# Sending one PSUM tile of a grouped edge update off before the other one's transposes

## The chip, the cores and the metric

The kernel runs on one core of one Trainium2 chip (trn2). The metric is the time on the device in microseconds, the whole program in one launch. Five engines work side by side and meet only through semaphores: TensorE (PE, with its weight loads shown as PEld), VectorE (DVE), ScalarE (ACT), GpSimd (POOL) and SyncE (SP), which issues DMAs.

## The reference

Two graph layers over 6250 nodes of 128 features and 206250 directed edges (100000 drawn pairs in both directions and one loop a node). The part that the change touches is the edge update between the two convolutions of the first layer:

```python
row, col = (edge_index[0], edge_index[1])
e_in = jnp.concatenate([x[row], x[col]], axis=-1)
ef = jax.nn.relu(e_in @ ei_w1 + ei_b1) @ ei_w2 + ei_b2
...
cat = jnp.concatenate([out1[row], out1[col], ef], axis=-1)
ef = _layernorm(ef + (jax.nn.relu(cat @ eu_w1 + eu_b1) @ eu_w2 + eu_b2), lne_g, lne_b)
ew = jax.nn.sigmoid(ef @ ew_w + ew_b)[:, 0]
```

For each edge two hidden vectors are needed: one of 64 features, `relu(e_in @ ei_w1 + ei_b1)`, called t here, and one of 128 features, `relu(cat @ eu_w1 + eu_b1)`, called u. The second needs the first, since `ef` is part of `cat`.

## The kernel before

Products of nodes with the weights are made once per node and stored as tables in memory, so an edge only adds a row of the source's table to a row of the destination's. Edges are sorted by destination. They are worked on in groups of 512 (4 tiles of 128); 4 groups make a step, and there are 404 groups in 101 steps. GpSimd gathers 4 times 128 rows of the source table for each group (`gather_rows`, L756). The destination's rows come from a window of 32 consecutive rows, which SyncE loads (L784 and L787); a one-hot matrix of 32 x 512, made by VectorE (`hotT_of`, L831), picks the right one for each edge in a matmul.

`edge_round(update)` is run twice in the program. Only the second run, with `update` true, has the functions `t_of`, `u_of` and the form of `z_of` that matter here. For one group, TensorE does this:

- `t_of`: four transposes (L958) put the 64 t features of the gathered rows into a PSUM tile `pt`; four more (L963) put the 128 u features into `pu`; a matmul (L968) with 32 rows of weights and 512 columns adds the destination's part onto `pt` and raises the semaphore `s_t` (in the lists `t_done`).
- `z_of`: eight matmuls (L985, L986; each of two instructions) turn the finished hidden vectors into 65 columns a tile in `pz`, and raise `s_z`.
- `u_of`: one matmul (L975) adds the destination's part and the contribution of t onto `pu` and raises `s_u`.

ScalarE answers in `relus`: when `s_t` is up it writes relu of `pt` to SBUF (L1085, raising `s_relu`, in the lists `t_relu_done`), and when `s_u` is up relu of `pu` (L1088, raising `s_urelu`, `u_relu_done`). VectorE takes `pz` (`take_z`, L842 and L843).

The order is written out by hand in TensorE's `step`: for group i it runs `t_of(i + 1)`, `z_of(i)`, `u_of(i + 1)`, so that ScalarE's two relus lie beside other TensorE work. `u_of(i + 1)` waits for the relu of t of its group; `z_of(i)` waits for the relu of u of its own. There are two buffers each of `pt`, `pu` and `pz`. After four groups `degree_of` (L1000) runs 32 small matmuls for the step before. GpSimd may overwrite a buffer of gathered rows only when `s_u` of the group that last used it is up, and SyncE stores the kept rows and loads the next windows by the same semaphore. `done(i)` is the semaphore's value once group i is through.

Of the kernel before, what the change touches and what calls it, by code (L numbers as in the profile page):

```python
# [16 lines left out]
def build(nc, x, src, dst, W1, b1, W2, b2, ln1_g, ln1_b, ln2_g, ln2_b, ei_w1, ei_b1, ei_w2, ei_b2,  # L17
          eu_w1, eu_b1, eu_w2, eu_b2, lne_g, lne_b, ew_w, ew_b, L1_W, L1_b, out):

    P = 128  # L20
# [6 lines left out]
    SUB = 4  # L27
# [24 lines left out]
    ED = ei_w2.shape[0]  # L52
    WE = ED + WIN
    PR = ED + D
# [4 lines left out]
    def done(i):  # L59

        return i + 1 + CREDIT

    ctx = ExitStack()
    with ctx:
# [116 lines left out]
        ident = sb("ident", [P, P])  # L181
# [39 lines left out]
        pu = [pb("pu0"), pb("pu1")]  # L221
# [17 lines left out]
        s_urelu = sem("u_relu_done")  # L239
# [532 lines left out]
        def edge_round(update):  # L772
            width = PR if update else ED
            rows = rows_again if update else rows_first
# [4 lines left out]
            with nc.Block() as block:  # L779
# [170 lines left out]
                def _(pe):  # L950
                    def t_of(it, par, k, u):

                        i = it * U + u
                        pe.wait_ge(s_relu, done(i - 2))
                        pe.wait_ge(s_gat[par][u], 16 * SUB * (k + 1))
                        pe.nop(nofuse=True)
                        for j in range(SUB):
                            nc.tensor.matmul(pt[u % 2][0:ED, j * P:(j + 1) * P], rows[:, par, u, j, 0:ED],  # L958
                                             ident[:, :], start=(j == 0), stop=False, is_transpose=True,
                                             skip_group_check=True)  # L960
                        pe.wait_ge(s_urelu, done(i - 2))
                        for j in range(SUB):
                            nc.tensor.matmul(pu[u % 2][:, j * P:(j + 1) * P], rows[:, par, u, j, ED:PR],  # L963
                                             ident[:, :], start=(j == 0), stop=False, is_transpose=True,
                                             skip_group_check=True)
                        pe.wait_ge(s_hotT, done(i))
                        pe.nop(nofuse=True)
                        nc.tensor.matmul(pt[u % 2][0:ED, :], win[ED:WE, par, u, 0:ED], tT[ED:WE, u, :],  # L968
                                         start=False, stop=True, skip_group_check=True).then_inc(s_t, 1)

                    def u_of(it, par, u):

                        i = it * U + u
                        pe.wait_ge(s_relu, done(i))
                        nc.tensor.matmul(pu[u % 2][:, :], win[0:WE, par, u, ED:PR], tT[0:WE, u, :],  # L975
                                         start=False, stop=True, skip_group_check=True).then_inc(s_u, 1)
# [40 lines left out]
                    def step(it, par, k, first, last):  # L1017
                        for u in range(U):
                            if not update:
                                q_of(it, par, k, u)  # L1020
                            elif u < U - 1:
                                t_of(it, par, k, u + 1)
                                z_of(it, u)
                                u_of(it, par, u + 1)
                            elif not last:
                                t_of(it + 1, 1 - par, k + par, 0)
                                z_of(it, u)
                                u_of(it + 1, 1 - par, 0)
                            else:
                                z_of(it, u)  # L1030
                        if not first:
                            for u in range(U):
                                degree_of(it - 1, u)
                    for s_ in (s_z, s_sum) + ((s_t, s_u) if update else ()):
                        pe.sem_inc(s_, CREDIT)
                    if update:
                        t_of(0, 0, 0, 0)
                        u_of(0, 0, 0)
# [1120 lines left out]
```

## Time and profile before

| | us |
|---|---|
| median of 3 runs | 8648.66 |
| lowest and highest | 8634.5, 8673.5 |
| the profiled execution | 8648.66 |
| its span, first to last instruction | 8646.9 |
| TensorE busy | 5889.4 (68%) |
| GpSimd busy | 3621.6 (42%) |
| VectorE busy | 3505.6 (41%) |
| ScalarE busy | 2858.8 (33%) |

The profiled execution has the time of the median run. The slices of the page are 216 us wide; the second run of `edge_round` is the stretch from about 3600 to 6820 us. The share of TensorE's clock is given as a part of full speed, 1.0 being 2.4 GHz and 0.5 being 1.2 GHz; a value between them is a mixture over a stretch.

### The profile page before, as it was taken

How to read it: one execution, taken by the hardware profiler on the slowest of the kernel's cores; microseconds unless marked ns; L12 is line 12 of the kernel's file. 1: busy time of each engine (PE TensorE's matmuls, PEld its weight loads, DVE VectorE, ACT ScalarE, POOL GpSimd, SP SyncE). 2: the span in 40 equal slices, each digit the busy share in tenths (PEclk: the TensorE clock that was granted, in tenths of full speed). 3: DMA queues.
4: the chain of work that ended last, by engine and by line, in shares of the span. 5: the costliest groups of instructions: out<-in, count | busy, mean ns of one | idle time of the engine just before them, and what ended most of it. 6: DMA issues, size and time to landing. Idle time of an engine off the chain costs nothing. (4 is left out here: it accounts for less than half of the span.)

```text
span 8646.9 us, 183238 instructions
## 1 busy us (share of the span) xinstructions
PE 5889.4 (68%) x47480; PEld 4509.3 (52%) x47480; DVE 3505.6 (41%) x16670; ACT 2858.8 (33%) x5414; POOL 3621.6 (42%) x5139
## 2 busy tenths in 40 slices
PE   2333333333333788588888888888888587779997
PEld 2333333333333577355555555555555376568886
DVE  3222222222222788322222222222222388878886
ACT  2112211221121555222222222222222255466664
POOL 2555555555554111354444544444544111312222
PEclk6555555555555666677777777777777667689998
DMA  4444444444443577444444444444444377400000
GB/s 119 112 111 111 113 110 112 111 113 111 109 111 102 180 221 213 113 134 122 124 125 125 131 124 124 128 126 127 132 123 126 87 222 219 155 12 0 0 0 30
DMA packets 899031, 1009.00 MB, mean 117 GB/s; under 512 B 158221, under 2 KB 689268, under 8 KB 898521
## 3 DMA queue, kind: packets, MB, share of 16 engines
q1 hardware_dynamic: 740522, 583.23, 23.0%
q0 software_dynamic: 155136, 423.83, 18.5%
q10 hardware_dynamic: 3296, 1.04, 0.1%
q8 instruction: 34, 0.56, 0.0%
q14 instruction: 43, 0.35, 0.0%
HBM read 767.92 MB, written 239.70 MB: 117 GB/s over the span
## 5 line engine op out<-in xcount | busy, mean ns | idle before, releaser
L756 POOL DMA_INDIRECT counts<-tab_pr,idx x1616 | 1547.0, 957 | 1622.4 <-PE pu L975 1089.4
L756 POOL DMA_INDIRECT counts<-tab_p,idx x1616 | 1537.9, 952 | 1075.6 <-issue 454.0
L1013 PE MATMUL pz<-tmpb,pieces 32*128 32x64 f32 x3232 | 790.1, 396 | 1435.6 <-issue 1400.3
L1013 PEld LDWEIGHTS pz<-tmpb,pieces 32*128 32x128 f32 x3232 | 746.5, 317 | 1472.9 <-issue 1456.5
L842 DVE BATCH_NORM_STATS2 st<-pz 128x6 f32<-128x64 f32 x1616 | 252.8, 219 | 2193.0 <-PE pz L986 1335.4
L848 DVE TENSOR_TENSOR pieces<-counts,pz 128x256 f32<-128x256 f32 x404 | 169.4, 419 | 1986.6 <-remote 1278.6
L1062 ACT ACTIVATE pieces<-pieces 32x512 f32<-32x512 f32 x404 | 252.9, 626 | 2067.4 <-remote 1286.7
L975 PE MATMUL pu<-pieces,tmpb 96*128 96x512 f32 x808 | 627.4, 869 | 318.0 <-ACT pieces L1085 247.6
L985 PEld LDWEIGHTS pz<-wz,pieces 96*128 96x128 f32 x3232 | 580.7, 224 | 437.1 <-issue 393.5
L985 PE MATMUL pz<-wz,pieces 96*128 96x65 f32 x3232 | 743.2, 317 | 23.5 <-ACT pieces L1088 23.1
L986 PE MATMUL pz<-wv,pieces 128*128 128x65 f32 x3232 | 722.3, 310 | 0.0
L1388 PE MATMUL pz<-counts,pieces 128*128 128x286 bf16 x4557 | 682.5, 284 | 0.1
L1088 ACT ACTIVATE pieces<-pu,eub 128x512 f32<-128x512 f32 x404 | 277.9, 688 | 1208.9 <-PE pu L975 913.2
L1331 POOL TENSOR_TENSOR acc<-acc,pieces 128x32 f32 x808 | 199.8, 247 | 1131.2 <-issue 1027.7
L1000 PE MATMUL pd<-pieces,wts 128*2 128x32 f32 x6464 | 399.3, 232 | 370.3 <-DVE acc L901 215.3
L1085 ACT ACTIVATE pieces<-pt 64x512 f32<-64x512 f32 x404 | 238.8, 591 | 1176.4 <-remote 565.4
L1000 PEld LDWEIGHTS pd<-pieces,wts 128*2 128x2 f32 x6464 | 363.2, 100 | 505.9 <-issue 364.4
L986 PEld LDWEIGHTS pz<-wv,pieces 128*128 128x128 f32 x3232 | 587.1, 226 | 0.1
L1363 DVE TENSOR_SCALAR pieces<-cell_ids,tmpb 128x540 bf16<-128x540 f16 x1612 | 571.8, 355 | 0.0
L968 PE MATMUL pt<-pieces,tmpb 32*64 32x512 f32 x808 | 533.3, 744 | 1.8 <-issue 1.7
L1452 POOL TENSOR_TENSOR acc<-acc,staged_sums 128x11 f32 x806 | 187.8, 233 | 788.0 <-issue 686.4
L1388 PEld LDWEIGHTS pz<-counts,pieces 128*128 128x128 bf16 x4557 | 442.0, 97 | 101.4 <-ACT counts L1415 0.4
(303 smaller groups left out, 9965.3 us busy)
## 6 DMA issues: line engine op xcount, KB each, us to landing
kept_d<-counts SPq DMA_DIRECT2D x808, 256.0 KB
counts<-kept_d SPq DMA_DIRECT2D x808, 256.0 KB
pieces<-rel_d SPq DMA_DIRECT2D x808, 64.0 KB
counts<-srcp_d SPq DMA_DIRECT2D x808, 64.0 KB
counts<-tab_p,idx POOLq DMA_INDIRECT x1616
counts<-tab_pr,idx POOLq DMA_INDIRECT x1616
tmpb<-tab_qs SPq DMA_DIRECT2D x404, 24.0 KB
tmpb<-tab_q SPq DMA_DIRECT2D x404, 8.0 KB
```

The source lines that it names most:

```text
L756: pool.indirect_dma_start(out=rows[:, par, u, j, 0:width], out_offset=None, in_=table, in_offset=bass.IndirectOffsetOnAxis(ap=idx[:, par, ...
L842: nc.vector.bn_stats(st16[:, u * SUB + j, :], z[:, j, 0:ED])
L968: nc.tensor.matmul(pt[u % 2][0:ED, :], win[ED:WE, par, u, 0:ED], tT[ED:WE, u, :], start=False, stop=True, skip_group_check=True).then_inc( ...
L975: nc.tensor.matmul(pu[u % 2][:, :], win[0:WE, par, u, ED:PR], tT[0:WE, u, :], start=False, stop=True, skip_group_check=True).then_inc(s_u, 1)
L985: nc.tensor.matmul(o, tT[0:WE, u, j * P:(j + 1) * P], wz[0:WE, :], start=True, stop=False)
L986: last = nc.tensor.matmul(o, uT[:, u % 2, j * P:(j + 1) * P], wv[:, :], start=False, stop=True)
L1000: last = nc.tensor.matmul(pd[u % 2][0:2, u // 2 * WIN:(u // 2 + 1) * WIN], wts[:, u, j, :], hot[:, :, u * SUB + j], start=(j == 0), stop=( ...
L1013: last = nc.tensor.matmul(pz[u % 2][:, j * ED:(j + 1) * ED], tT[ED:WE, u, j * P:(j + 1) * P], win[ED:WE, par, u, 0:ED], start=True, stop=True)
L1062: nc.scalar.activation(tT[ED:WE, u, :], apart, ACT.Relu, bias=1.0, scale=-1.0).then_inc(s_hotT, 1)
L1088: nc.scalar.activation(uT[:, u % 2, :], pu[u % 2][:, :], ACT.Relu, bias=eub1[:, 0:1]).then_inc(s_urelu, 1)
L1363: last = nc.vector.tensor_scalar(hit_c[:, g % 2, j, :], cell_ids[:, :], code[:, ds(i * 2 + j, 1)], None, ALU.is_equal)
L1388: last = nc.tensor.matmul(pz[par][:, 0:CN], h3[:, k, t, :], counts[:, par, t, :], start=(t == 0 and k == 0), stop=(t == NT - 1 and k == 2))
```

## The change

In `t_of` the four transposes into `pu`, with the wait on `s_urelu` ahead of them, are moved behind the matmul that finishes `pt`. `t_of` is only called with `update` true, so the added `if update` has no effect. Nothing is added or dropped.

```diff
                             nc.tensor.matmul(pt[u % 2][0:ED, j * P:(j + 1) * P], rows[:, par, u, j, 0:ED],
                                              ident[:, :], start=(j == 0), stop=False, is_transpose=True,
                                              skip_group_check=True)
-                        pe.wait_ge(s_urelu, done(i - 2))
-                        for j in range(SUB):
-                            nc.tensor.matmul(pu[u % 2][:, j * P:(j + 1) * P], rows[:, par, u, j, ED:PR],
-                                             ident[:, :], start=(j == 0), stop=False, is_transpose=True,
-                                             skip_group_check=True)
                         pe.wait_ge(s_hotT, done(i))
                         pe.nop(nofuse=True)
                         nc.tensor.matmul(pt[u % 2][0:ED, :], win[ED:WE, par, u, 0:ED], tT[ED:WE, u, :],
                                          start=False, stop=True, skip_group_check=True).then_inc(s_t, 1)
+                        if update:
+                            pe.wait_ge(s_urelu, done(i - 2))
+                            for j in range(SUB):
+                                nc.tensor.matmul(pu[u % 2][:, j * P:(j + 1) * P], rows[:, par, u, j, ED:PR],
+                                                 ident[:, :], start=(j == 0), stop=False, is_transpose=True,
+                                                 skip_group_check=True)
```

TensorE, in the second run of `edge_round`, from the end of one `u_of` through `t_of`, `z_of` (only its first pair is shown) to the next. Before:

```order
L975 MATMUL pu<-pieces,tmpb 128x512 [waits t_relu_done]
L958 MATMUL pt<-ident,counts 64x128 [waits t_relu_done,rows_in1_3]
L958 MATMUL pt<-ident,counts 64x128 x3
L963 MATMUL pu<-ident,counts 128x128 [waits u_relu_done]
L963 MATMUL pu<-ident,counts 128x128 x3
L968 MATMUL pt<-pieces,tmpb 64x512 [waits hotT_ready]
L985 MATMUL pz<-wz,pieces 128x65 [waits z_copied,u_relu_done]
L986 MATMUL pz<-wv,pieces 128x65
```

and after, where the lines below the change have moved down by one (L963 is now the finishing matmul, L968 the transposes into `pu`, L976 `u_of`, L986 and L987 `z_of`):

```order
L976 MATMUL pu<-pieces,tmpb 128x512 [waits t_relu_done]
L958 MATMUL pt<-ident,counts 64x128 [waits t_relu_done,rows_in1_3]
L958 MATMUL pt<-ident,counts 64x128 x3
L963 MATMUL pt<-pieces,tmpb 64x512 [waits hotT_ready]
L968 MATMUL pu<-ident,counts 128x128 [waits u_relu_done]
L968 MATMUL pu<-ident,counts 128x128 x3
L986 MATMUL pz<-wz,pieces 128x65 [waits z_copied,u_relu_done]
L987 MATMUL pz<-wv,pieces 128x65
```

The finishing matmul now stands ahead of four transposes that it stood behind, and its wait for the one-hot matrix comes four transposes earlier; `z_of` follows the transposes where it followed the finishing matmul.

## Rows read from the trace of the kernel before

**Rows 1.** The page: the profiled span, then TensorE's work and clock by slice.
```profile
span 8646.9 us, 183238 instructions
PE   2333333333333788588888888888888587779997
PEclk6555555555555666677777777777777667689998
```
**Rows 2.** Busy time by stage; columns us, engines' busy time, granted clock, DMA share, GB/s.
```profile
200.00:2860.00 2660.00, 978.59 (x6481) 921.86 (x6482) 642.01 (x1861) 542.51 (x909) 1515.37 (x1670) 0.50 0.40 109
3600.00:6820.00 3220.00, 2776.08 (x14506) 1823.03 (x14506) 768.07 (x3836) 835.66 (x1210) 1548.73 (x1696) 0.74 0.46 125
```
**Rows 3.** Groups by line from 3600 to 6820 us: busy, mean ns; idle before.
```profile
L975 PE MATMUL pu<-pieces,tmpb 96*128 96x512 f32 x806 | 625.3, 868 | 317.3 <-ACT pieces L1085 247.6 <-issue 69.6
L968 PE MATMUL pt<-pieces,tmpb 32*64 32x512 f32 x804 | 530.2, 744 | 1.8 <-issue 1.7
L958 PE MATMUL pt<-ident,counts 128*64 128x128 f32 x1608 | 351.5, 357 | 12.8 <-issue 12.5
L963 PE MATMUL pu<-ident,counts 128*128 128x128 f32 x1608 | 343.1, 352 | 8.5 <-issue 8.5
```
**Rows 4.** The longest waits of the same stretch: us in total, times, longest.
```profile
ACT pieces L1085 <- remote: 565.4, 121, 14.9
PE pu L975 <- ACT pieces L1085: 247.6, 96, 4.8
PE pd L1000 <- DVE acc L901: 77.1, 37, 5.2
```
**Rows 5.** Timeline of one group at full clock: start us, length us, engine, line.
```profile
5025.06 0.48 DVE L831 TENSOR_SCALAR pieces<-pieces,iota_col 32x512 f32<-32x512 f32 x1 [0.15 <-DVE zl L882]
5029.93 1.08 PE L975 MATMUL pu<-pieces,tmpb 96*128 96x512 f32 x2
5030.85 0.60 PE L958 MATMUL pt<-ident,counts 128*64 128x128 f32 x4
5031.05 0.69 ACT L1088 ACTIVATE pieces<-pu,eub 128x512 f32<-128x512 f32 x1 [2.25 <-issue]
5031.28 0.60 PE L963 MATMUL pu<-ident,counts 128*128 128x128 f32 x4
5031.81 1.07 PE L968 MATMUL pt<-pieces,tmpb 32*64 32x512 f32 x2
5032.81 0.44 PE L985 MATMUL pz<-wz,pieces 96*128 96x65 f32 x2
5033.08 0.39 PE L986 MATMUL pz<-wv,pieces 128*128 128x65 f32 x2
5033.31 0.39 PE L985 MATMUL pz<-wz,pieces 96*128 96x65 f32 x2
5034.42 0.39 PE L986 MATMUL pz<-wv,pieces 128*128 128x65 f32 x2
5037.99 0.59 ACT L1085 ACTIVATE pieces<-pt 64x512 f32<-64x512 f32 x1 [6.25 <-remote]
5038.07 0.62 DVE L842 BATCH_NORM_STATS2 st<-pz 128x6 f32<-128x64 f32 x4 [6.18 <-remote]
```
**Rows 6.** Timeline at full clock, another step's same place.
```profile
4998.15 1.07 PE L968 MATMUL pt<-pieces,tmpb 32*64 32x512 f32 x2
4999.93 0.59 ACT L1085 ACTIVATE pieces<-pt 64x512 f32<-64x512 f32 x1 [1.86 <-PE pt L968]
5000.98 1.08 PE L975 MATMUL pu<-pieces,tmpb 96*128 96x512 f32 x2
5005.90 0.63 DVE L842 BATCH_NORM_STATS2 st<-pz 128x6 f32<-128x64 f32 x4 [7.92 <-remote]
5005.95 0.69 ACT L1088 ACTIVATE pieces<-pu,eub 128x512 f32<-128x512 f32 x1 [5.42 <-remote]
```
**Rows 7.** Timeline at half clock.
```profile
5050.74 1.06 PE L963 MATMUL pu<-ident,counts 128*128 128x128 f32 x4
5051.73 1.97 PE L968 MATMUL pt<-pieces,tmpb 32*64 32x512 f32 x2
5053.63 0.69 PE L985 MATMUL pz<-wz,pieces 96*128 96x65 f32 x2
5053.74 0.59 ACT L1085 ACTIVATE pieces<-pt 64x512 f32<-64x512 f32 x1 [2.91 <-PE pt L968]
```
**Rows 8.** Timeline, the row behind the relu of rows 5.
```profile
5038.63 1.22 PE L975 MATMUL pu<-pieces,tmpb 96*128 96x512 f32 x1 [3.82 <-ACT pieces L1085]
```

## The prediction

> **What bounds the kernel now.** I read the page first, then busy time by stage, then the groups by line of the stage with the change, then its waits, and last the timeline of single groups. The page shows TensorE at 8 tenths and a clock of about 7 tenths through the slices from the 17th to the 31st, and at 3 tenths in the first third of the program [rows 1]. By stage, the changed code runs only from 3600 to 6820 us: there TensorE is busy for 2776 of 3220 us, the next engine, GpSimd, for 1549, at a granted clock of 0.74 [rows 2]. The first run of the edge work (200 to 2860 us, clock 0.50) doesn't call the changed function. So TensorE bounds the stage, through its own work and through what idle time it has left, 444 us by these numbers.
>
> The waits tell who owns that idle time. The largest on TensorE is `u_of` (L975) waiting for ScalarE's relu of t (L1085): 247.6 us in 96 waits, 2.58 us each; next comes `degree_of` with 77.1 us in 37 waits [rows 4]. The other lines of `t_of` wait for next to nothing: 12.8, 8.5 and 1.8 us over all 404 groups [rows 3]. The change can therefore earn little but a part of these 247.6 us.
>
> At half clock the relu of t is in time: the finishing matmul runs from 5051.73 to 5053.70, the relu starts at 5053.74 and takes 0.59 us, beside a `z_of` that lasts longer than that [rows 7]. The waits come at full clock. In the shown group the finishing matmul ends at 5031.81 + 1.07 = 5032.88, `z_of` at 5034.42 + 0.39 = 5034.81, but the relu starts only at 5037.99, and VectorE, which waits for `z_of`, at 5038.07 [rows 5]; `u_of` starts at 5038.63, 3.82 us of idle time later [rows 8]. Both readers start together, long after the matmuls that they wait for: signals of TensorE were held back as a body, and ScalarE was not the slow one. The waits of the relu put down to no local releaser are 565 us in 121 [rows 4]. The same place of another step differs a little [rows 6]: there the relu started at 4999.93, 0.71 us behind its matmul (4999.22), so that `u_of` ran at 5000.98 without a wait, and it was the two later signals, of `z_of` and `u_of`, that came only at 5005.9. A signal sent before the hold begins gets through.
>
> **The change part by part.** It removes and adds no instruction. It moves four transposes of each of 404 groups from ahead of the finishing matmul to behind it.
>
> Time on TensorE: the four transposes into `pu` take 0.53 us from their start to that of the finishing matmul (5031.28 to 5031.81), against 0.43 us for the four into `pt` (5030.85 to 5031.28), so 0.10 us of it is the step from 128 rows of weights to 32 [rows 5]. Leaving the 32-row form costs again: the finishing matmul takes 1.00 us to `z_of`'s start against 0.92 us for the equal columns of L975 (5029.93 to 5030.85), and `z_of`'s first pair is 0.27 us long where a later one is 0.23 [rows 5]. The price of going in and out is about 0.10 + 0.08 + 0.04 = 0.22 us a group. In the new order there is still one way in, from the `pt` transposes, and one way out, now into the `pu` transposes. I take 0 for the difference. Its bounds: once more the way in costs 404 x 0.10 = 40 us at full clock, and at half clock (0.99 us from L963 to L968 [rows 7], against two times 0.43, so 0.13) 404 x 0.13 = 53 us; once less gives the same with the other sign.
>
> The Trainium skill ("TensorE: Matmul & The Clock Gate", Part 3) says that a weight load is pulled ahead of a running matmul where the row groups differ. The rows show the finishing matmul entering 0.10 us late behind transposes that use all row groups, which agrees. By that rule the load of the first `pu` transpose, which uses all four row groups, can't run beside the finishing matmul, just as `z_of`'s first load couldn't, and the sum would stay where it is.
>
> The signal `s_t`: it comes earlier by the four transposes, 0.53 us at full clock and 0.99 us at half clock (5050.74 to 5051.73) [rows 5, 7]. At half clock nothing waited for it, so it is worth 0 there; `z_of` hides the relu, and would also hide it if it came later by all of the 0.99.
>
> At full clock it is worth something where the hold of the signals begins in just these 0.53 us. In rows 5 the relu of u started at 5031.05, at once behind its matmul (5031.01), so the hold began between that and 5032.88, in 1.87 us. If it begins anywhere in them alike, 0.53 / 1.87 = 28% of the 96 waits are avoided. 28% of 247.6 us is 70 us. Bounds: 0, if the hold always begins earlier than the new end of the matmul or what is saved is lost at the next signal; all 247.6 us, if it always begins within the last 0.53 us. Each escaped wait is taken at its full 2.58 us: behind it `u_of` and the next transposes can run under the hold, as L975 does at 5000.98 [rows 6]. Since idle time at full clock is what goes, I take no second gain from the clock.
>
> Waits moved: the wait for the one-hot matrix comes 0.53 us earlier. It was written at 5025.06 + 0.48 = 5025.54 and is used at 5031.81 [rows 5], so 5.7 us of slack are left after the move. The wait for the relu of u two groups back was already met when `z_of` of that group ran, so it holds nothing in either place. `z_of` still waits for the relu of u of its own group: that ends at 5031.74 and `z_of` starts at 5032.81, 1.07 us later [rows 5]; neither moves, since the same instructions lie between them. Behind `s_u`, GpSimd's gathers and SyncE's transfers start earlier by as much as `u_of` does; the DMA share of the stage is 0.46 [rows 2], so I charge nothing.
>
> The sum against the profiled execution: 8648.7 - 70 = about 8579 us, I say 8580. That execution (span 8646.9, 1.8 us around it) has just the median's time of 8648.66, so no correction follows. The three runs before lie between 8634.5 and 8673.5; less than 0.5%, 43 us, can't be told from no change.
>
> **The rivals.**
>
> *Nothing is gained.* The hold begins ahead of both places, for instance with the transposes into `pt`, or an escaped wait comes back at `z_of` or at `degree_of`, since the step that escaped still stood until 5005.9 [rows 6]. For it: both kinds of hold end in the same way, with all signals at once. Against it: in that step the next `u_of` was done by then. Time: 8648.7 less 0 to 40, about 8640.
>
> *Most of the waits go.* If the hold is brought on during the last part of `t_of`, the signal now leaves ahead of it nearly every time. 8648.7 - 247.6 = 8401 us at the most, 8450 with a fifth of the waits left. Against it: some of the 96 waits are only as long as a short delay, and a step that escapes at the relu of t can still be held at its end [rows 6].
>
> *Slower.* TensorE changes its form once more. Ahead of the finishing matmul 64 columns of weights are in place and behind it 128 are wanted; if the way out into transposes costs a whole exposed load more than that into `z_of`, and `z_of` keeps its own first load exposed, each group pays 0.13 us or more at half clock: 53 us, and twice that if both ends pay. For it: 404 groups pay it at both clocks, while the gain is only had at full clock. Against it: `z_of` would follow 128-row transposes, as L963 follows L958 now, without a gap. It decides from 0.28 us a group on, where 404 x 0.28 = 113 us outweigh the 70 us and 43 more. Time: 8648.7 + 53 = 8702 with no gain beside it.
>
> **How the numbers follow.** Some of the waits avoided, 8580: 0.42. Most of them, 8450: 0.10. Nothing gained: 0.31. Slower: 0.17. A few hundredths of the first and of the last case lie within 0.5% of no change (0.02 and 0.01), so faster by over 0.5% gets 0.50, within it 0.34, slower 0.16. The likeliest case alone, with 12% to 50% of the waits avoided, spans 8525 to 8620. The range for 8 in 10 is 8450 to 8700: down to most of the waits, up to one more change of form.
>
> **What would show it.** Right: the wait of `u_of` for the relu of t falls from 247.6 us to about 178, in about 70 waits, and TensorE's busy time in the stage is as before within 1%; the transposes into `pu` take 0.43 to 0.55 us as four at full clock. The time from the start of the `pt` transposes to `z_of`'s first matmul stays at 1.96 us at full clock (5030.85 to 5032.81). Wrong: that time grows by over 0.1 us (slower), or the wait of L976 stays above 230 us (nothing gained), or it falls and `degree_of` or `z_of` shows what it lost. What would overturn the argument as a whole is a granted clock in the stage away from 0.74 by more than 0.02, since the order of one group then matters less than what share of groups runs at full clock.

## The result and the profile after

The changed kernel takes 8998.51 us (median of 4 runs, 8951.02 to 9049.85) against 8661.08 us (8634.5 to 8674.61) for the kernel before on the same chip: a ratio of 1.039, 95% interval 1.035 to 1.043. It is slower. The forecast was 8580, and its range ended at 8700.

The page of the profiled execution of after (8939.39 us), the rows that answer to [rows 1]:

```profile
span 8937.6 us, 183238 instructions
...
PE 6507.8 (73%) x47480; PEld 4885.6 (55%) x47480; DVE 3498.7 (39%) x16670; ACT 2857.0 (32%) x5414; POOL 3605.2 (40%) x5139
...
PE   3333333333334886899999999999999768769997
...
PEclk6555555555555666556555565555665666689998
```

Through the slices of the stage TensorE is now at 9 tenths, not 8, and the granted clock at 5 and 6 tenths, not 7. The same by stretch (columns: stretch in us, its length, busy time and instructions of PE, PEld, DVE, ACT and POOL, granted clock, DMA share, GB/s) of after; the first stretch is the stage with the change, the second the first run of the edge work:

```profile
3600.00:7110.00 3510.00, 3370.23 (x14500) 2177.67 (x14498) 760.57 (x3834) 833.00 (x1209) 1536.52 (x1696) 0.58 0.43 115
200.00:2860.00 2660.00, 979.89 (x6475) 924.54 (x6476) 644.71 (x1865) 542.86 (x910) 1513.73 (x1672) 0.50 0.41 109
```

Against [rows 2] the stage has grown from 3220 to 3510 us, by 290, and that is the whole difference of the two profiled executions (the medians lie 337 us apart, since the profiled one of after is a fast one): outside it 8646.9 - 3220 = 5426.9 us stood before and 8937.6 - 3510 = 5427.6 now. Inside, TensorE's idle time fell from 444 to 140 us, by 304. Its busy time grew from 2776 to 3370 us, by 594, with the same instructions. The granted clock fell from 0.74 to 0.58.

The groups that answer to [rows 3] and the waits that answer to [rows 4], both of after from 3600 to 7110 us:

```profile
L976 PE MATMUL pu<-pieces,tmpb 96*128 96x512 f32 x804 | 730.4, 1007 | 78.6 <-issue 46.1 <-ACT pieces L1086 32.5
...
L963 PE MATMUL pt<-pieces,tmpb 32*64 32x512 f32 x804 | 689.9, 953 | 1.6 <-issue 1.6
...
L968 PE MATMUL pu<-ident,counts 128*128 128x128 f32 x1608 | 396.0, 392 | 0.8 <-issue 0.8
L958 PE MATMUL pt<-ident,counts 128*64 128x128 f32 x1604 | 381.3, 385 | 2.2 <-issue 2.2
```

```profile
PE pz L986 <- ACT pieces L1089: 49.3, 16, 24.9
...
PE pu L976 <- ACT pieces L1086: 32.5, 29, 4.6
PE pd L1001 <- DVE acc L901: 4.9, 4, 3.1
...
ACT pieces L1086 <- remote: 318.0, 76, 5.6
```

The idle time ahead of `u_of` (L976) fell from 317.3 to 78.6 us, its wait for the relu of t from 247.6 us in 96 waits to 32.5 in 29, and that of `degree_of` from 77.1 to 4.9; only the wait of `z_of` for the relu of u grew, from 23.1 to 49.3. So the waits that the forecast spoke of did go, and more of them than it said. But the matmuls of `t_of`, `u_of` and `z_of` got longer: `u_of` took 730.4 us against 625.3 for the same work. Those of `degree_of` did not (199.2 us against 199.7).

### The profile page after: what moved, and what is told of

Read it like the earlier page. It is cut to its first block and busy times, and to the rows that moved or that the text cites. A ratio compares the mean times of both kernels' runs of the same rounds, so it can differ in the third digit from the quotient of the medians.

```text
span 8937.6 us, 183238 instructions
## 1 busy us (share of the span) xinstructions
PE 6507.8 (73%) x47480; PEld 4885.6 (55%) x47480; DVE 3498.7 (39%) x16670; ACT 2857.0 (32%) x5414; POOL 3605.2 (40%) x5139
## 5 line engine op out<-in xcount | busy, mean ns | idle before, releaser
L986 PE MATMUL pz<-wz,pieces 96*128 96x65 f32 x3232 | 882.0, 370 | 49.3 <-ACT pieces L1089 49.3
L987 PE MATMUL pz<-wv,pieces 128*128 128x65 f32 x3232 | 916.6, 380 | 0.0
L986 PEld LDWEIGHTS pz<-wz,pieces 96*128 96x128 f32 x3232 | 780.3, 296 | 53.8 <-ACT pieces L1089 53.8
L976 PE MATMUL pu<-pieces,tmpb 96*128 96x512 f32 x808 | 734.4, 1008 | 79.9 <-issue 47.4
L987 PEld LDWEIGHTS pz<-wv,pieces 128*128 128x128 f32 x3232 | 780.6, 296 | 0.0
L963 PE MATMUL pt<-pieces,tmpb 32*64 32x512 f32 x808 | 693.9, 953 | 1.6 <-issue 1.6
L968 PEld LDWEIGHTS pu<-ident,counts 128*128 128x128 f32 x1616 | 255.1, 195 | 560.8 <-issue 530.3
```

Source lines behind the costliest of these rows:

```text
L986: nc.tensor.matmul(o, tT[0:WE, u, j * P:(j + 1) * P], wz[0:WE, :], start=True, stop=False)
L987: last = nc.tensor.matmul(o, uT[:, u % 2, j * P:(j + 1) * P], wv[:, :], start=False, stop=True)
```

## The experiments

The question is why the granted clock fell, since that is where the 594 us are. One theory is that TensorE comes back to full clock behind an unbroken run of `u_of` and the eight transposes, which the change cuts in two with the 32-row matmul of `pt`; the rivals are the earlier signal itself, which could set ScalarE and then GpSimd off at a worse time, and some cost of the new order whatever the clock does. Chips differ (the kernel before took 8555 to 8689 us on those used), so every comparison goes by the ratio to the kernel before on the same chip.

**The new order without the early signal.** The last of the transposes into `pu` raises `s_t`, in place of the finishing matmul (against the changed kernel).

```diff
-                                         start=False, stop=True, skip_group_check=True).then_inc(s_t, 1)
-                        if update:
-                            pe.wait_ge(s_urelu, done(i - 2))
-                            for j in range(SUB):
-                                nc.tensor.matmul(pu[u % 2][:, j * P:(j + 1) * P], rows[:, par, u, j, ED:PR],
-                                                 ident[:, :], start=(j == 0), stop=False, is_transpose=True,
-                                                 skip_group_check=True)
+                                         start=False, stop=True, skip_group_check=True)
+                        pe.wait_ge(s_urelu, done(i - 2))
+                        for j in range(SUB):
+                            last = nc.tensor.matmul(pu[u % 2][:, j * P:(j + 1) * P], rows[:, par, u, j, ED:PR],
+                                             ident[:, :], start=(j == 0), stop=False, is_transpose=True,
+                                             skip_group_check=True)
+                        last.then_inc(s_t, 1)
```

> The changed order (transposes into pt, finishing matmul, transposes into pu, z_of, u_of), but the signal s_t is raised by the last transpose into pu, where the order of before had it in time. Theory A, the clock: the unbroken run u_of, pt transposes, pu transposes is what preceded the rises to full clock, and the change cuts it; then this kernel is as slow as the changed one, about 8990 us, with a granted clock near 0.62. Theory B, the signal: the early relu and what it sets off (ScalarE, gathers, stores) disturbs the rest; then this kernel is back near 8660 us and 0.68. Theory C, the price of form: the way in and out of 32-row weights costs more in the new order; then about 8990 us too, but with each group longer at the same clock.

Measured: 9076.05 us against 8662.14, a ratio of 1.048 (1.043 to 1.053). The stage took 3640 us at this row:

```profile
3600.00:7240.00 3640.00, 3466.59 (x14481) 2230.69 (x14479) 759.73 (x3831) 835.96 (x1209) 1533.36 (x1692) 0.57 0.41 111
```

The clock is as low as in after without the early signal, and the time is higher. The early signal isn't what costs; the order is. A price of form would give the same time, but the group times at equal clock, further down, leave no room for it. `u_of` waited 141.5 us in 62 waits for the relu of t.

Both kernels were run again, side by side on another chip, to size the signal:

> The changed kernel once more, beside the two others of this comparison on one chip. All theories: 1.035 to 1.043 of the time before, as measured first.

> The changed order with the old time of the signal, in more rounds: the distance to the changed kernel is what the early signal alone is worth once the clock is lost. The forecast's term for it was 70 us with the old clock; in single rounds the distance was 1.0475 to 1.0391, some 73 us. If the early signal is worth the same at either clock: 0.8% more than the changed kernel. If it is only worth something at full clock, of which there is little left: no more than 0.3%.

Measured: 8829.55 us (1.031, 1.025 to 1.037) with the early signal and 8919.04 (1.040, 1.035 to 1.045) without, against 8567.38; the stage's clock 0.60 and 0.58, the wait for the relu of t 10.0 us in 5 and 66.7 in 44. The kernel with the early signal is 89.5 us faster in this order on this chip, and 9076.05 - 8998.51 = 77.5 us by the first round. The intervals of the ratios touch or overlap (1.035 to 1.043 and 1.043 to 1.053; 1.025 to 1.037 and 1.035 to 1.045), so it is a likely size, not a certain one. The stages of the second pair, with the signal early and late:

```profile
3600.00:6970.00 3370.00, 3257.57 (x14440) 2103.68 (x14438) 758.00 (x3813) 826.26 (x1205) 1522.09 (x1674) 0.60 0.43 118
```

```profile
3600.00:7115.00 3515.00, 3402.93 (x14446) 2195.36 (x14444) 758.70 (x3820) 834.23 (x1207) 1514.59 (x1675) 0.58 0.42 114
```

TensorE's idle time is 112 us in both. The wait for the relu of t is 57 us shorter with the early signal, but `z_of` waits 53.3 us for the relu of u in place of 2.6; what differs is busy time, under a clock of 0.60 against 0.58.

**Another order that keeps the run whole: the `pu` transposes ahead of the `pt` transposes.**

```diff
+                        pe.wait_ge(s_urelu, done(i - 2))
                         for j in range(SUB):
-                            nc.tensor.matmul(pt[u % 2][0:ED, j * P:(j + 1) * P], rows[:, par, u, j, 0:ED],
+                            nc.tensor.matmul(pu[u % 2][:, j * P:(j + 1) * P], rows[:, par, u, j, ED:PR],
...
-                        pe.wait_ge(s_urelu, done(i - 2))
                         for j in range(SUB):
-                            nc.tensor.matmul(pu[u % 2][:, j * P:(j + 1) * P], rows[:, par, u, j, ED:PR],
+                            nc.tensor.matmul(pt[u % 2][0:ED, j * P:(j + 1) * P], rows[:, par, u, j, 0:ED],
```

> The transposes into pu come ahead of those into pt, and the finishing matmul behind both: the run u_of and eight transposes is unbroken as in the kernel before, and s_t has its old time. Theory A: as before, 8640 to 8690 us, clock 0.68. Theory B: as before too. Theory C: as before within 20 us, since the forms follow each other in the same way.

Measured: 8661.48 us against 8662.14, 1.001 (0.999 to 1.003), a granted clock of 0.75 and 270.4 us of waits for the relu of t. Moving these instructions costs nothing by itself; the eight transposes stand together behind `u_of`, and the clock is that of before.

**Both at once: the `pu` transposes moved to just ahead of the `u_of` that they belong to.** The signal of t leaves as early as in after, and the transposes into `pu`, `u_of` and those into `pt` follow each other with no 32-row matmul between them.

```diff
     def t_of(it, par, u):
...
-                        pe.wait_ge(s_urelu, done(i - 2))
-                        for j in range(SUB):
-                            nc.tensor.matmul(pu[u % 2][:, j * P:(j + 1) * P], rows[:, par, u, j, ED:PR],
-                                             ident[:, :], start=(j == 0), stop=False, is_transpose=True,
-                                             skip_group_check=True)
...
     def u_of(it, par, u):
...
+                        pe.wait_ge(s_urelu, done(i - 2))
+                        for j in range(SUB):
+                            nc.tensor.matmul(pu[u % 2][:, j * P:(j + 1) * P], rows[:, par, u, j, ED:PR],
+                                             ident[:, :], start=(j == 0), stop=False, is_transpose=True,
+                                             skip_group_check=True)
                         pe.wait_ge(s_relu, done(i))
```

> The transposes into pu go all the way to u_of, behind z_of: pt transposes, finishing matmul, z_of, pu transposes, u_of. The signal s_t is as early as in the changed kernel, but pu transposes, u_of and the next group's pt transposes are one unbroken run of the old length. Theory A: the clock is back near 0.68 and the waits for the relu of t stay away, so 8660 us or less, down to about 8500. Theory B: the early relu does the harm, so about 8990 us. Theory C: the finishing matmul is next to z_of again, as before, so no loss from form; near 8660.

Measured: 8391.2 us (8324.57 to 8432.36) against 8662.14, 0.970 (0.966 to 0.974). It is the fastest version that computes everything. Its stage row, and its waits of TensorE in that stretch:

```profile
3600.00:6480.00 2880.00, 2556.44 (x14455) 1685.96 (x14456) 761.25 (x3822) 823.38 (x1207) 1555.38 (x1692) 0.78 0.51 140
```

```profile
PE pz L985 <- ACT pieces L1088: 159.1, 62, 28.4
PE pu L975 <- ACT pieces L1085: 89.7, 42, 4.8
```

The time is below the 8500 that was expected at the best, and this execution (8324.57 us) is the fastest of the four. The clock is 0.78, and the wait for the relu of t is 89.7 us against 247.6. `z_of` now waits 159.1 us for the relu of u, where it waited 23.1 us before. Idle time in the stage is 2880 - 2556 = 324 us against 444, and busy time 2556 against 2776 us.

**Work added at either side.** A second block of `pu` transposes, whose output is written over, goes into each group: in `filler_before` the order is pt, pu, finishing matmul, pu; in `filler_behind` it is pt, finishing matmul, pu, pu. Both issue the same instructions. `filler_before` against the kernel before:

```diff
                                          start=False, stop=True, skip_group_check=True).then_inc(s_t, 1)
+                        if update:
+                            pe.wait_ge(s_urelu, done(i - 2))
+                            for j in range(SUB):
+                                nc.tensor.matmul(pu[u % 2][:, j * P:(j + 1) * P], rows[:, par, u, j, ED:PR],
+                                                 ident[:, :], start=(j == 0), stop=False, is_transpose=True,
+                                                 skip_group_check=True)
```

> The changed kernel with four more transposes into pu, of which the result is overwritten, between the pt transposes and the finishing matmul: 4 x 404 transposes of extra work, and the run u_of and eight transposes is whole again. At half clock the extra work is 404 x 0.86 = 347 us, at full clock 404 x 0.43 = 174 us. Theory A: the clock comes back to 0.68 or more, and the time is about 8660 + 175 to 260 = 8830 to 8920 us, below the changed kernel in spite of more work. Theories B and C: the extra work is added to the changed kernel's time, 9170 to 9340 us.

> The changed kernel with the same four extra transposes into pu as in the run with the filler ahead, but placed behind the finishing matmul, beside the real ones, so the run of u_of and the pt transposes stays cut. Theory A (the clock rises after an unbroken run of u_of and eight transposes): clock near 0.62 and 8990 plus 404 x 0.86 = 347 at half clock, about 9300 us, 400 us more than with the same work ahead (8907). Rival A2 (any more transposes lift the clock, wherever they stand, as their share of TensorE's time grows): near 8907.

> The filler behind the finishing matmul in more rounds, beside the changed kernel. Theory A (the place decides): at least 2% above the 1.028 of the same filler ahead. Rival A2 (more transposes anywhere do the same): within 1% of it.

Measured: 1.028 (1.022 to 1.034) with the whole run kept; 1.054 (1.036 to 1.073) and, on another chip, 1.034 (1.027 to 1.041) with it cut. The windows of the three stages, in this order:

```profile
3600.00:7040.00 3440.00, 3100.93 (x16101) 2111.25 (x16102) 764.66 (x3831) 835.04 (x1210) 1542.61 (x1691) 0.72 0.43 117
```

```profile
3600.00:7250.00 3650.00, 3539.57 (x16022) 2393.14 (x16021) 757.27 (x3815) 830.32 (x1205) 1517.66 (x1670) 0.61 0.40 109
```

```profile
3600.00:7075.00 3475.00, 3339.01 (x16035) 2263.34 (x16033) 758.52 (x3813) 827.96 (x1204) 1521.98 (x1671) 0.65 0.42 115
```

The clock goes the way of the theory, 0.72 against 0.61 and 0.65. The time doesn't follow it as far as was expected: the repeat of `filler_behind` lies only 0.6% above `filler_before`, and their intervals overlap. Part of the reason is in the waits: `filler_before` pays 229.0 us in 90 waits of `u_of` for the relu of t, `filler_behind` 12.0 us in 15 and 19.0 in 16. And `filler_behind` has a higher clock than after (0.58 to 0.60), though its run is cut in the same place. The clock record, which the trace keeps of when TensorE ran at which clock, tells these apart. The stage of `filler_behind` has 35 and 44 rises to full clock, after and its repeat 39 and 43, so the cut leaves as few; but a stretch at full clock lasts 23.1 and 24.4 us on average there, against 15.1 and 16.4. More transposes behind the cut went with later falls, not with more rises. `filler_before` has 122 rises.

**A shorter step between.** Ahead of the finishing matmul stand two narrow matmuls into `pu` (65 columns, 128 rows of weights) in place of its four transposes, and the `pu` transposes stand behind it, by the same added block as in `filler_before`.

```diff
                         pe.wait_ge(s_urelu, done(i - 2))
-                        for j in range(SUB):
-                            nc.tensor.matmul(pu[u % 2][:, j * P:(j + 1) * P], rows[:, par, u, j, ED:PR],
-                                             ident[:, :], start=(j == 0), stop=False, is_transpose=True,
-                                             skip_group_check=True)
+                        for j in range(2):
+                            nc.tensor.matmul(pu[u % 2][:, j * (ED + 1):(j + 1) * (ED + 1)], ident[:, :], wv[:, :],
+                                             start=True, stop=True, skip_group_check=True)
```

> The changed kernel with another filler ahead of the finishing matmul: two matmuls of 65 columns on 128 rows (four instructions with their four weight loads), which take 0.86 us at half clock as four transposes do, the form of z_of. Their result is overwritten. Theory A in its plain form (the run only has to be unbroken work of any kind): clock near 0.68 and about 8900 us, as with four transposes. Theory A in its narrow form (it is the kind of work: transposes and long matmuls lift the clock, z_of's 65-column matmuls don't): clock 0.62 or below and about 9300 us.

Measured: 9031.11 us against 8555.35, 1.055 (1.040 to 1.071), a clock of 0.65 and 152.3 us of waits for the relu of t. The clock lies between, and the time meets neither expectation. Which work brings the clock back is taken up below by counting the rises.

**Half of the transposes moved.**

```diff
-                        for j in range(SUB):
+                        for j in range(SUB // 2):
...
+                        for j in range(SUB // 2, SUB):
+                            nc.tensor.matmul(pu[u % 2][:, j * P:(j + 1) * P], rows[:, par, u, j, ED:PR],
+                                             ident[:, :], start=False, stop=False, is_transpose=True,
+                                             skip_group_check=True)
```

> Only two of the four transposes into pu go behind the finishing matmul, two stay ahead: the run is u_of and six transposes. No work is added. Theory A: a time between 8660 and 8990 us and a clock between 0.62 and 0.68, since shorter runs lift the clock less often. Theory C (the price of going in and out of the 32-row form): as the changed kernel, 8990 us, since the sequence of forms is the same.

Measured: 8563.16 us against 8555.35, 1.001 (0.998 to 1.003), where the expectation allowed anything from the time before to that of the changed kernel. Its stage:

```profile
3600.00:6800.00 3200.00, 2927.69 (x14417) 1901.08 (x14414) 758.20 (x3807) 826.98 (x1203) 1519.66 (x1670) 0.69 0.45 124
```

This "no difference" is two effects that cancel: the clock is 0.69, not 0.74, and TensorE's busy time 2928 us, not 2776; idle time is 272 us, not 444, and in it the wait for the relu of t 109.7 us, not 247.6. The row is that of the slowest of its eight executions and stands against a trace from another chip, but the clock of the whole program says the same on one chip: 0.661 to 0.670 in the eight, 0.675 to 0.683 in the kernel before. Without the clock column one would have taken the edit for idle.

**The falls, and the order without them.** Only the first 128 rows of each group are gathered in this stage, in the order of before and in the changed order; the waits that count the gathers are changed to match.

```diff
+            GN = 1 if free is s_u else SUB
...
-                    for j in range(SUB):
+                    for j in range(GN):
                         pool.indirect_dma_start(
```

> The kernel before, with one of the four gathers of a group left out three times (only the first 128 rows of each group are gathered in the edge update with update true; the rest keeps what lies in the buffer), so its output isn't the reference's. Its order on TensorE is that of before. Theory H (the held-back signals at full clock belong to GpSimd's bursts of gathers): the waits of the relu of t for a remote release fall from 565 us to below 150 and u_of's wait for it from 248 us to below 60; with the clock as before the stage gets 200 us shorter. Rival (the holds come from something else on the chip or in the record of it): the same waits stay within a third of their size.

> The changed order, with only the first 128 rows of each group gathered in the edge update with update true (output not the reference's), beside the same with the order of before (7515 us, granted clock 1.00 through that stage). Theory A (the order decides only how soon the clock rises again after a fall, and the falls follow idle time under held-back signals): where nothing is held back the clock stays at 1.00 in the changed order too and the time is 7515 us within 40. Rival A3 (the changed order draws the clock down by itself, whatever the gathers): a clock in the stage below 0.9 and over 7700 us.

Measured in one run each: 7514.84 us (before on that chip: 8567.38) and 7551.99 us (8689.48 on that chip). A stretch of the stage in each:

```profile
3600.00:5500.00 1900.00, 1889.27 (x12986) 1302.10 (x12986) 678.84 (x3428) 737.17 (x1082) 388.51 (x451) 1.00 0.35 98
```

```profile
3600.00:5500.00 1900.00, 1889.60 (x12933) 1283.47 (x12932) 676.63 (x3414) 737.85 (x1081) 388.66 (x450) 0.99 0.36 98
```

TensorE is busy for 99% of the stretch in either order. All that its waits show in these 1900 us is 7.4 us for VectorE's `acc` in the first and 7.2 us in the second, none for a relu. With one gather of four no signal of TensorE is held back, and from its first rise on the clock doesn't fall again in the stage. The expectation for the first kernel had kept the clock as it was, and so missed most of what its stage lost; only the fall of the waits was as expected.

The second kernel was expected to stay at 1.00, and its 0.99 is a part of the answer. In both, TensorE enters the stage at half clock. The order of before in 4 us from its first `u_of` on, then the changed order in 76 us from its first `u_of` on and behind them:

```profile
3551.00:3555.00 4.00, 4.00 (x11) 2.31 (x12) 0.00 (x0) 0.69 (x1) 2.18 (x4) 0.50 0.74 220
```

```profile
3571.00:3647.00 76.00, 76.00 (x264) 48.05 (x262) 12.57 (x64) 15.70 (x23) 12.05 (x15) 0.50 0.27 73
3648.00:5500.00 1852.00, 1841.60 (x12757) 1253.12 (x12756) 667.23 (x3368) 726.12 (x1064) 382.52 (x442) 1.00 0.36 99
```

In the order of before the clock rises at 3555.1, behind the first `u_of` (3550.94) and its eight transposes. In the changed order TensorE works for 76 us without any idle time at half clock and comes to full clock only behind the first `degree_of` of the stage (3644.32). No held signal has a part in this: here, in one run of each, it is the order alone that decides how soon the clock rises. Once it is up the order makes no difference (12757 matmuls in 1852 us, against 12986 in 1900, both 6.8 to 6.9 a us). So the changed order does not make the clock fall and costs nothing at full clock; it costs where the clock is down, and the falls make that happen over and over.

The rows also give a base for an estimate of what the clock costs. At full clock 14506 matmuls of this stage would take 1889.27 x 14506 / 12986 = 2110 us. Before, they took 2776, which is 666 more, and after 3370, 1260 more. That estimate is rough, as some matmuls may be missing from a trace, but the difference of 594 us doesn't depend on it.

## Why the prediction failed

**The bound: right.** TensorE set the stage's length before and after, and the time outside the stage differs by 0.7 us. GpSimd is busy for 1536.52 of 3510 us.

**The price of the moved transposes, taken as 0: right.** At half clock in after (columns: start, time, engine, line, operation, tiles, shape):

```profile
5003.07 2.02 PE L976 MATMUL pu<-pieces,tmpb 96*128 96x512 f32 x2
5004.88 1.06 PE L958 MATMUL pt<-ident,counts 128*64 128x128 f32 x4
5005.87 1.96 PE L963 MATMUL pt<-pieces,tmpb 32*64 32x512 f32 x2
5007.76 1.11 PE L968 MATMUL pu<-ident,counts 128*128 128x128 f32 x4
5008.67 0.53 PE L986 MATMUL pz<-wz,pieces 96*128 96x65 f32 x2
...
5011.98 2.02 PE L976 MATMUL pu<-pieces,tmpb 96*128 96x512 f32 x2
5013.93 1.97 PE L1001 MATMUL pd<-pieces,wts 128*2 128x32 f32 x32
5015.83 1.06 PE L958 MATMUL pt<-ident,counts 128*64 128x128 f32 x4
5016.82 1.35 PE L963 MATMUL pt<-pieces,tmpb 32*64 32x512 f32 x2
5018.11 0.66 PE L968 MATMUL pu<-ident,counts 128*128 128x128 f32 x4
...
5021.67 0.60 PE L958 MATMUL pt<-ident,counts 128*64 128x128 f32 x4
5022.20 1.07 PE L963 MATMUL pt<-pieces,tmpb 32*64 32x512 f32 x2
5023.20 0.66 PE L968 MATMUL pu<-ident,counts 128*128 128x128 f32 x4
5023.69 0.33 PE L986 MATMUL pz<-wz,pieces 96*128 96x65 f32 x2
```

From the start of the `pt` transposes to `z_of` a group takes 5008.67 - 5004.88 = 3.79 us at half clock and 5023.69 - 5021.67 = 2.02 at full. The same distance before was 3.74 us from the rows of one half clock group (5049.89 to 5053.63) and 1.96 at full clock [rows 5]. On to the next `u_of` the half clock group takes 5011.98 - 5004.88 = 7.10 us against 5057.10 - 5049.89 = 7.21, and the full clock group 2.02 + (5025.43 - 5023.69) = 3.76 against 5000.98 - 4997.18 = 3.80 before. What the way to `z_of` gained in length, `z_of` gives back. The rival "Slower" had its sign right and its mechanism wrong: no group pays for a change of form. The prediction puts the 0.10 us ahead of the finishing matmul down to row groups in use; the four transposes into `pt` use all of them too and follow each other in 0.43 us [rows 5], so that alone does not make a weight load late.

**The early signal, 70 us: the signal does get out, but the size agrees in part by luck.** The two pairs of kernels give 77.5 and 89.5 us. The forecast had 28% of the waits avoided, each at its full length. The early signal took away far more of them: 141.5 - 32.5 = 109 of 141.5 us (77%) in the first pair, 66.7 - 10.0 = 57 of 66.7 (85%) in the second, and in `pu_at_u`, at a clock of 0.78, the wait is 64% shorter than before. That would fit a hold that mostly begins late in `t_of`, as the rival "Most of the waits go" had it. But a good part came back at `z_of`, as "Nothing is gained" had it: in the second pair 51 of the 57 us, with idle time the same to 1 us. A share that was too low and a return that was left out met near 70, and the gain stands in busy time, through the clock, and not in idle time. Whether the signal lifted the clock from 0.58 to 0.60 or the two executions just differ isn't shown. The rest of the fall from 247.6 us isn't the signal's: `late_signal`, with no early signal, has only 141.5 and 66.7 us of these waits and 5.1 us at `degree_of` against 77.1, since the waits come at full clock and there is less of it.

**The step that failed: "I take no second gain from the clock".** The forecast kept the granted clock of 0.74 as a constant of the stage and looked only at the sign of a gain. Its last paragraph named the clock as what would overturn the argument, and gave it no term and no case. The trace of before already had what could have warned of it. The stretch ahead of [rows 5] in the timeline of TensorE before shows it:

```profile
5023.40 2.02 PE L975 MATMUL pu<-pieces,tmpb 96*128 96x512 f32 x2
5025.21 1.06 PE L958 MATMUL pt<-ident,counts 128*64 128x128 f32 x4
5026.06 1.06 PE L963 MATMUL pu<-ident,counts 128*128 128x128 f32 x4
5027.05 1.12 PE L968 MATMUL pt<-pieces,tmpb 32*64 32x512 f32 x2
5028.10 0.44 PE L985 MATMUL pz<-wz,pieces 96*128 96x65 f32 x2
```

and the granted clock, third from last in each row, in stretches before, inside and behind it:

```profile
5023.40:5025.20 1.80, 1.80 (x3) 0.61 (x4) 1.34 (x9) 0.00 (x0) 0.00 (x0) 0.50 0.00 0
5025.20:5027.10 1.90, 1.90 (x10) 1.45 (x8) 0.33 (x1) 1.63 (x2) 0.87 (x1) 0.50 0.11 38
5027.20:5032.80 5.60, 5.60 (x30) 3.26 (x30) 1.34 (x7) 1.83 (x4) 3.79 (x4) 1.00 0.64 177
5032.90:5037.30 4.40, 1.91 (x16) 1.77 (x16) 0.00 (x0) 0.00 (x0) 3.05 (x4) 1.00 0.43 121
5037.50:5044.20 6.70, 5.57 (x42) 3.69 (x42) 2.72 (x14) 2.87 (x4) 2.06 (x3) 0.50 0.34 96
```

This is one whole turn. At half clock (1.2 GHz) `u_of` and the eight transposes run without a gap from 5023.40 to 5027.05, and the clock rises to 2.4 GHz at the end of them. The signal due at 5032.88 is held back; TensorE is busy for 1.91 of the next 4.40 us; and the clock is back at half when `u_of` is let go. In the stage's clock record this rise happens 156 times in before and 39 times in after. The mean time at half clock until the next rise is 10.7 us in before and 75.7 us in after.

In after the group from 5003.07 to 5008.67 has the same work, just as dense, and the clock stays at half: 1.96 us of the 32-row matmul now lie between the transposes. It rises only where `degree_of` stands behind `u_of`, in all 39 cases, as from 5011.98 on: the finishing matmul that starts at 5016.82 takes 1.35 us, between the 1.96 of half clock and the 1.07 of full. The windows of after around this:

```profile
5003.00:5012.00 9.00, 9.00 (x31) 5.74 (x30) 1.34 (x7) 1.28 (x2) 3.99 (x5) 0.50 0.40 99
5012.00:5017.80 5.80, 5.80 (x41) 3.03 (x40) 2.58 (x14) 2.28 (x3) 2.29 (x3) 0.53 0.31 84
5017.90:5040.00 22.10, 19.87 (x107) 13.72 (x106) 6.13 (x32) 5.90 (x9) 12.91 (x15) 0.88 0.55 151
```

In 9 us TensorE is busy for all 9 and stays at 0.50. Being busy alone did not bring the clock back here.

Counted over the stage of every run with all gathers, the clock record gives the table below. A group is taken from the end of one `z_of` to the end of the next; "run" is what TensorE does in a group without `degree_of` with no 32-row matmul in between. Three groups of four have no `degree_of`. The groups counted are those that begin at half clock, and behind each count stands in how many of them the clock rose. Where two numbers stand, the second is the repeat on another chip.

| kernel | run | without `degree_of` | rose | with `degree_of` | rose | clock |
|---|---|---|---|---|---|---|
| before | `u_of`, 8 transposes | 129 | 66 | 53 | 52 | 0.74 |
| `pu_first` | `u_of`, 8 transposes | 126 | 64 | 60 | 60 | 0.75 |
| `pu_at_u` | 4 transposes, `u_of`, 4 transposes | 21 | 11 | 88 | 88 | 0.78 |
| `filler_before` | `u_of`, 8 transposes | 137 | 27 | 66 | 65 | 0.72 |
| `half_moved` | `u_of`, 6 transposes | 152 | 48 | 64 | 42 | 0.69 |
| `filler_65` | `u_of`, 4 transposes, 2 narrow matmuls | 171 | 9 | 89 | 67 | 0.65 |
| after | `u_of`, 4 transposes | 216, 196 | 0, 0 | 96, 91 | 38, 40 | 0.58, 0.60 |
| `late_signal` | `u_of`, 4 transposes | 237, 223 | 0, 0 | 98, 97 | 45, 45 | 0.57, 0.58 |
| `filler_behind` | `u_of`, 4 transposes | 198, 162 | 0, 0 | 75, 68 | 34, 40 | 0.61, 0.65 |

Where the run is cut behind four transposes, not one of 1232 groups without `degree_of` brought the clock back, in six traces; where it is whole, about half of them did (66 of 129, 64 of 126, 11 of 21), but only 27 of 137 in `filler_before`. With `degree_of` in the run fewer than 6 of 10 rose where it is cut and nearly all where it is whole; `pu_at_u` owes its clock above all to these. And in no trace did the clock rise during `z_of`, which takes 3.31 us of a group at half clock in after (5008.67 to 5011.98).

For the falls the Trainium skill ("TensorE: Matmul & The Clock Gate", Part 1, "HAM oscillation") describes a TensorE that drops to the lower clock while it waits between bursts of matmuls; the stretch from 5032.90 to 5037.50 agrees. It is not the whole account of this trace: of the 156 falls in before, 130 have an idle gap of over 0.5 us in the 5 us ahead of them, and 26 have none. One of these, at 5013.5:

```profile
5010.10:5013.50 3.40, 3.29 (x21) 2.17 (x19) 0.48 (x1) 0.00 (x0) 1.94 (x2) 1.00 0.45 118
5013.60:5017.00 3.40, 2.68 (x6) 1.36 (x7) 1.94 (x8) 1.16 (x2) 0.00 (x0) 0.50 0.08 30
```

On the rises the same page of the Trainium skill, in Part 4 ("PE-mode transpose"), says that transposes don't engage the full clock and don't count as busy in the same way. Here the trace differs: the clock rose behind eight transposes in a row at 5027, and four transposes took 0.43 us at full clock [rows 5]; and two narrow matmuls in place of four transposes brought rises in 9 of 171 groups, not 66 of 129. So the measurement decides. Weighed against these rows ahead of the result, that rule would have raised the question of what brings the clock back.

**The range.** Its upper end, 8700, was one change of form for each group. The stage ran at a clock that rose from 0.50 to 1.00 156 times in 101 steps, and by the estimate above 666 us of the time before were its price; a change in its neighbourhood can move that in either direction. No bound was set for it.

**Left open.** Why signals of TensorE are held back for some 5 us while GpSimd's gathers run at full clock: `few_gathers` shows that the gathers, or the transfers that they start, are the condition, not how they do it. Which work exactly brings the clock back: `filler_before` has the same run as before and far fewer rises in the groups without `degree_of`, so "`u_of` and eight transposes in a row" is not the whole rule. And what makes it fall: most falls come behind idle time, and with one gather of four idle time and falls are gone together, but 26 falls had no such gap ahead of them, and a fall without the gathers was not tried.

## What to carry to other kernels

Where the granted clock of the bounding stage lies between its two levels, it is a term of the sum: look up what the engine did ahead of a rise and a fall, and ask whether the edit cuts that run. An early signal isn't free if its price is a 32-row matmul in the middle of a dense run; here the same signal came just as early, and 3.0% of the time was gained instead of 3.9% lost, when the transposes were moved to the other side of the relu's wait, in front of their own `u_of`. And an edit with no effect on the time (`half_moved`) may hide a clock loss and a wait gain of the same size, so read both.

## What the hardware showed that I had not expected

- TensorE can be busy without a gap at half clock for long: 76.00 of 76.00 us at 0.50 in the changed order with one gather of four, where the order of before was at full clock after some 4 us.
- The stage pays 666 us to half clock even before the change (2776 against an estimated 2110 us of busy time), more than all its idle time of 444 us.
- With three quarters of the gathers of this stage left out, and the order of before, its granted clock is 1.00 behind its first 4 us and no wait for a relu is left on TensorE: 7514.84 against 8567.38 us for the program.
- Half clock hides held signals: with the signal at its old time, the wait for the relu of t is 141.5 and 66.7 us at a clock of 0.57 and 0.58, and 247.6 at 0.74. Together with the early signal this took 304 us of idle time away while the stage got 290 us longer.
- In none of these traces did the clock rise during `z_of` (65 columns a matmul), and with the 32-row matmul behind four transposes none of 1232 groups without `degree_of` brought it back.
